# Top-two routing and token scatter moved into the rows of softmax attention

## The edit

The routing pass goes. Its choice (`choose`), its ranks (`ranks`) and its slots (`assign`) are done row by row in the attention pass, which becomes eight rows deep; the running count per expert is kept in `filled`. Each expert has a region of 8192 rows of `slotted`, so that a slot can be given before the final counts are known, and GpSimd scatters each row of `zn` straight from its buffer (`send`), two scatters ahead of the root of the second norm and two behind it. The experts' weights are loaded when the fifth row is. The experts' pass no longer scatters: it writes zeros behind the end of each region, builds a table of where each tile starts, reads that table by register for each tile, and makes weights and compact slots of the tokens beside the first tiles, which it stores at its end. Zeros in the token pass are written for the second expert layer's array alone, 5 fills instead of 12.

```diff
-FILLS = 12
+FILLS = 5
+REGION = (N + 2 * SLOTS - 1) // SLOTS * SLOTS
...
@@ softmax_attention_pass, sync
-            def step(l, a, n0, b1, b2, b3, b4):
+            def step(l, a, n0, b1, b2, b3, b4, b5):
+                if l is not None and isinstance(l.b, int) and l.b == 4:
+                    expert_weights.load(sp, io)
...
-                    sp.dma_start(io["zn"][b4.b], zn[0:TR, b4.u]).then_inc(stored[b4.u], 16)
-                    sp.dma_start(io["logits"][b4.b], logits[0:TR, b4.u]).then_inc(stored[b4.u], 16)
+                if b5 is not None:
+                    sp.wait_ge(slots_ready, b5.b + 1)
+                    sp.dma_start(io["slots"][b5.b], slots[0:TR, b5.u]).then_inc(slots_stored[b5.u], 16)
+                    sp.dma_start(io["best"][b5.b], best[0:TR, b5.u].rearrange("p n t -> p (n t)"))\
+                        .then_inc(slots_stored[b5.u], 16)
@@ tensor, in project_out at step 0
+            def ranks(r):
+                pe.wait_ge(mask_ready, r.b + 1)
+                nc.tensor.matmul(ps_low[0:TR], keep["tri"][0:TR, 0:TR], mask[0:TR], start=True, stop=True)
+                nc.tensor.matmul(ps_sum[0:TR], keep["onesb"][0:TR, 0:TR], mask[0:TR], start=True, stop=True)\
+                    .then_inc(ranks_ps, 1)
@@ gpsimd
-                for row, ln in ((b4, ln3), (a, ln1), (a, ln2)):
+            def send(r, t):
+                pool.wait_ge(slots_ready, r.b + 1)
+                for n in range(2):
+                    nc.gpsimd.indirect_dma_start(
+                        io["slotted"], bass.IndirectOffsetOnAxis(ap=slots[0:TR, r.u, 2 * t + n:2 * t + n + 1], axis=0),
+                        zn[0:TR, r.u, t, :], None).then_inc(sent[r.u], 16)
+
+                for row, ln in ((b4, ln3), (a, ln1)):
                     if row is not None:
                         inverse_root(nc, pool, ln, row.b)
+                if b5 is not None:
+                    send(b5, 0)
+                if a is not None:
+                    inverse_root(nc, pool, ln2, a.b)
+                if b5 is not None:
+                    send(b5, 1)
@@ vector
+            def choose(r, n):
+                if n == 0:
+                    dve.wait_ge(slots_stored[r.u], r.k * 32 + 32)
+                    dve.wait_ge(logits_done, r.b + 2)
+                source = logits if n == 0 else left
+                top_ = best[0:TR, r.u, n]
+                chr_.link(nc.vector.tensor_reduce(top_, source[0:TR], AX.X, ALU.max))
+                for t in range(2):
+                    chr_.of(nc.vector.scalar_tensor_tensor(work[0:TR, 0, t], source[0:TR, t], best[0:TR, r.u, n, t:t + 1],
+                                                           keep["falling"][0:TR], ALU.is_equal, ALU.mult))
+                chr_.sync()
+                chr_.link(nc.vector.tensor_reduce(first[0:TR], work[0:TR, 0], AX.X, ALU.max))
+                chr_.link(nc.vector.tensor_tensor(hot[0:TR, n], work[0:TR, 0],
+                                                  first[0:TR].unsqueeze(2).to_broadcast([TR, 2, EXPERTS]), ALU.is_equal))
+                if n == 0:
+                    chr_.link(nc.vector.scalar_tensor_tensor(left[0:TR], hot[0:TR, 0], -BIG, logits[0:TR], ALU.mult, ALU.add))
+                else:
+                    nc.vector.tensor_tensor(mask[0:TR], hot[0:TR, 0], hot[0:TR, 1], ALU.add).then_inc(mask_ready, 1)
+
+            def assign(r):
+                dve.wait_ge(ranks_ps, r.b + 1)
+                ch.link(nc.vector.tensor_tensor(filled[0:TR, 1], filled[0:TR, 0], ps_sum[0:TR, 0], ALU.add))
+                ch.link(nc.vector.tensor_tensor(rank[0:TR], filled[0:TR], ps_low[0:TR], ALU.add))
+                ch.of(nc.vector.tensor_tensor(filled[0:TR, 0], filled[0:TR, 1], ps_sum[0:TR, 1], ALU.add))
+                ch.of(nc.vector.tensor_tensor(work[0:TR], hot[0:TR], rank[0:TR].unsqueeze(1).to_broadcast([TR, 2, 2, EXPERTS]),
+                                              ALU.mult))
+                ch.link(nc.vector.tensor_reduce(slot_f[0:TR], work[0:TR], AX.X, ALU.add))
+                nc.vector.tensor_copy(slots[0:TR, r.u].rearrange("p (t n) -> p n t", n=2), slot_f[0:TR]).then_inc(slots_ready, 1)
...
                     if s == 0 and b4 is not None:
                         residual(b4)
+                    if s == 0 and b5 is not None:
+                        assign(b5)
+                    if s >= 4 and b4 is not None:
+                        choose(b4, s - 4)
@@ experts_pass, sync
+            if placed:
+                for e in range(EXPERTS):
+                    end = sp.value_load(filled[0:1, e:e + 1], min_val=0, max_val=EXPERTS * REGION)
+                    sp.dma_start(io["slotted"][bass.ds(end, SLOTS), :], zeros[:]).then_inc(ends_filled, 16)
...
+                sp.dma_start(best[0:TR].rearrange("p b n t -> p b (n t)"), io["best"].rearrange("b p c -> p b c"))\
+                    .then_inc(best_in, 16)
+                sp.dma_start(slots_i[0:TR].rearrange("p (b c) -> p b c", c=4), io["slots"].rearrange("b p c -> p b c"))\
+                    .then_inc(slots_in, 16)
+                sp.wait_ge(table_ready, 1)
+                sp.wait_ge(ends_filled, 16 * EXPERTS + 16)
...
-                    rows_ = io["slotted"][bass.ds(a.b * SLOTS, SLOTS), :]
+                return io["slotted"][bass.ds(sp.value_load(keep["tile_from"][0:1, bass.ds(r.b, 1)], min_val=0,
+                                                      max_val=EXPERTS * (REGION + SLOTS) - SLOTS), SLOTS), :]
...
+            if placed:
+                sp.wait_ge(chosen_ready, 1)
+                sp.dma_start(io["weights"].rearrange("b p c -> p b c"), chosen[0:TR].rearrange("p b t n -> p b (t n)"))\
+                    .then_inc(chosen_stored, 16)
+                sp.wait_ge(slots_ready, 1)
+                sp.dma_start(io["slots"].rearrange("b p c -> p b c"), slots_i[0:TR].rearrange("p (b c) -> p b c", c=4))\
+                    .then_inc(chosen_stored, 16)
+                sp.wait_ge(chosen_stored, 32)
```

More of the change, by code:

```diff
@@ L1488, in softmax_attention_pass @@
         znT = c.sb("znT", [DH + 1, 2, S])
-        logits = c.sb("logits", [128, 2, 2, EXPERTS])
+        logits = c.sb("logits", [128, 2, EXPERTS])
+        left = c.sb("left", [128, 2, EXPERTS])
+        work = c.sb("work", [128, 2, 2, EXPERTS])
+        hot = c.sb("hot", [128, 2, 2, EXPERTS])
+        first = c.sb("first", [128, 2])
+        mask = c.sb("mask", [128, 2, EXPERTS], BF16)
+        rank = c.sb("rank", [128, 2, EXPERTS])
+        best = c.sb("best", [128, 2, 2, 2])
+        slot_f = c.sb("slot_f", [128, 2, 2])
+        slots = c.sb("slots", [128, 2, 4], I32)
+        filled = keep["filled"]
         ln1, ln2, ln3 = (NormTiles(c, f"n{i}_") for i in range(1, 4))
@@ L1537, in softmax_attention_pass @@
         logits_done = c.sem("logits_done")
+        mask_ready = c.sem("mask_ready")
+        ranks_ps = c.sem("ranks_ps")
+        slots_ready = c.sem("slots_ready")
+        slots_stored = [c.sem(f"slots_stored{u}") for u in range(2)]
+        sent = keep["sent"]
+        routing = c.sem("routing")
+        placing = c.sem("placing")
         chain_a = c.sem("chain_a")
@@ L1699, in turn_att, with project_out @@
                 last.then_inc(attT_ps, 1)
-            def project_out(r):
+            def ranks(r):
[3 more added lines that the diff above has]
+                    .then_inc(ranks_ps, 1)
+            def project_out(r, before):
                 pe.wait_ge(attT_ready, r.b + 1)
+                if before is not None:
+                    ranks(before)
                 for t in range(2):
@@ L1719, in step @@
                         if b4 is not None:
-                            project_out(b4)
+                            project_out(b4, b5)
+                        elif b5 is not None:
+                            ranks(b5)
                     if s == 1:
@@ L1774, in _ @@
                 act.sem_inc(ax_stored[u], 16)
-                act.sem_inc(stored[u], 48)
+                act.sem_inc(stored[u], 16)
+                act.sem_inc(slots_stored[u], 32)
                 act.sem_inc(top_in[u], 16)
@@ L1949, in step @@
                     if s == 1 and b4 is not None:
+                        if not (isinstance(b4.b, int) and b4.b < 2):
+                            dve.wait_ge(sent[b4.u], b4.k * 64)
                         norm_apply(nc, dve, x2, zn[:, b4.u], ln3, b4.b).then_inc(zn_ready, 1)
@@ L2036, in place_slots @@
     ch.link(nc.vector.tensor_copy(tile_expert[0:1, 0:n], s[0:1, 16:16 + n]))
[L2039 to L2109, removed]
@@ L2143, in experts_pass @@
         w1, w2, b2, gb = weights.w1, weights.w2, weights.b2, weights.gb
-        rows_x = c.sb("rows_x", [128, 2, 2, D])
-        slots = c.sb("slots", [128, 2, 2 * choices], I32)
+        placed = source is None
+        if placed:
+            s = c.sb("s", [128, 16 + 3 * TILES2])
+            base = c.sb("base", [1, EXPERTS + 1])
+            moved = c.sb("moved", [128, EXPERTS])
+            slots_i = c.sb("slots_i", [128, B * 4], I32)
```

(45 more changed lines are left out.)

119 lines of the change are left out of this document (90 added, 29 removed).

## What the kernel has to compute

```python
x = x + o @ proj_w + proj_b                       # after softmax attention, [32, 250, 192]
h2 = _ln(x, ln2_g, ln2_b).reshape(B * S, D)       # 8000 tokens of 192
logits = h2 @ gate_w + gate_b                     # 8 experts
wts, sel = jax.lax.top_k(logits, 2)
wts = jax.nn.softmax(wts, axis=-1)
cw = (jax.nn.one_hot(sel, E) * wts[..., None]).sum(axis=1)
for e in range(E):
    he = jax.nn.gelu(h2 @ w1[e] + b1[e], approximate=False)
    res = res + cw[:, e:e + 1] * (he @ w2[e] + b2[e])
return x + res.reshape(B, S, D)
```

## The kernel as it stood

| | |
|---|---|
| median of three runs | 5010.52 us (5010.02 to 5010.67) |
| profiled execution, its own time | 4995.77 us |
| its span | 4993.9 us |
| busy, share of the span | PE 68%, DVE 53%, ACT 38%, POOL 13% |
| stretch 2200 to 2300 us (attention) | PE 94.06 us, DVE 66.61, ACT 55.77, POOL 9.98; clock 1.00 |
| stretch 2827 to 3045 us (scatter) | PE 0, DVE 0, ACT 0, POOL 152.42 us; clock 0.50 |

### Profiler output for the unedited kernel

One profiled execution on the slowest core, in us unless ns is written; L12 is line 12 of the kernel. 1 busy time (PEld: TensorE's weight loads), 2 busy tenths in 40 slices (PEclk: granted clock), 3 DMA queues, 4 the chain that ended last, 5 costly groups with the idle time before them and its releaser, 6 DMA issues. The chain is left out here.

```text
span 4993.9 us, 76866 instructions
## 1 busy us (share of the span) xinstructions
PE 3417.4 (68%) x22355; PEld 2442.5 (49%) x22356; DVE 2662.9 (53%) x5608; ACT 1874.4 (38%) x3711; POOL 673.4 (13%) x665
## 2 busy tenths in 40 slices
PE   3997888858888842999999005999956760019940
PEld 2665555533333321566665005999945650019940
DVE  3666888879999975566665201222236636102222
ACT  0111222229888852455555003555522210005520
POOL 1000000000000000010100262000036500230024
PEclk9998555555555555899999557999967665559975
DMA  3111111111101112112121432111124422221124
GB/s 128 43 46 35 37 35 37 35 28 31 32 27 32 32 43 83 56 65 73 65 73 57 120 86 61 50 50 50 51 84 129 124 89 87 40 66 50 51 87 133
DMA packets 337229, 312.43 MB, mean 63 GB/s; under 512 B 149052, under 2 KB 306219, under 8 KB 335616
## 3 DMA queue, kind: packets, MB, share of 16 engines
q1 hardware_dynamic: 294400, 255.08, 17.3%
q0 software_dynamic: 36864, 37.31, 2.8%
q10 hardware_dynamic: 5888, 19.12, 1.0%
HBM read 165.84 MB, written 144.77 MB: 62 GB/s over the span
## 5 line engine op out<-in xcount | busy, mean ns | idle before, releaser
L2301 DVE COPY experts_w1s<-weights_w 128x1158 f32 x202 | 154.5, 765 | 617.6 <-ACT experts_gT L2271 417.8
L2234 PE MATMUL experts_ps_o<-weights_w,experts_gT 128*128 x2424 | 447.6, 335 | 0.0
L2271 ACT ACTIVATE experts_gT<-experts_ps_h,experts_w1s 128x128 f32<-128x128 f32 x1212 | 334.3, 375 | 286.7 <-PE experts_ps_h L2225 286.7
L2264 ACT ACTIVATE experts_xT<-experts_ps_x,weights_gb 128x128 f32<-128x128 f32 x404 | 163.0, 454 | 743.0 <-PE experts_ps_x L2211 743.0
L2234 PEld LDWEIGHTS experts_ps_o<-weights_w,experts_gT 128*128 128x128 f32 x2424 | 388.3, 190 | 24.4
L2210 PE MATMUL experts_ps_x<-kept_ident,experts_x 128*128 128x128 f32 x202 | 56.1, 277 | 492.7 <-DMA experts_x<-slotted 490.6
L2306 DVE TENSOR_TENSOR experts_out<-experts_ps_o,weights_b 128x192 f32<-128x192 f32 x202 | 72.2, 358 | 547.8 <-PE experts_ps_o L2234 547.8
L1890 DVE TENSOR_REDUCE fattn_top<-fattn_ps_s 125x4 f32<-125x1000 f32 x192 | 230.3, 1199 | 195.9 <-PE fattn_ps_s L1617 195.6
L2221 PE MATMUL experts_ps_h<-experts_xT,experts_w1s 128*128 128x128 f32 x2424 | 306.3, 276 | 0.0
L2221 PEld LDWEIGHTS experts_ps_h<-experts_xT,experts_w1s 128*128 128x128 f32 x2424 | 289.3, 193 | 0.0
L2285 POOL DMA_INDIRECT slotted<-experts_rows_x,experts_slots x192 | 228.6, 1190 | 410.1 <-DMA experts_slots<-slots 296.0
(11 more groups left out here) (393 smaller groups left out, 7394.2 us busy)
## 6 DMA issues: line engine op xcount, KB each, us to landing
experts_x<-slotted SPq DMA_DIRECT2D x202, 96.0 KB, 1.9
slot_out<-experts_out SPq DMA_DIRECT2D x202, 96.0 KB, 1.6
slotted<-tok_zeros ACTq DMA_DIRECT2D x12, 1056.0 KB, 15.1
qk<-quant_qk SPq DMA_DIRECT2D x32, 375.0 KB
isoft_qk<-qk SPq DMA_DIRECT2D x32, 375.0 KB
hxl<-fattn_ax SPq DMA_DIRECT2D x32, 375.0 KB
fattn_cx<-hxl SPq DMA_DIRECT2D x32, 375.0 KB
weights_w<-in_w SPq DMA_DIRECT2D x16, 579.0 KB, 12.2
```

The lines of the kernel that those rows point to most:

```text
L2234: last = nc.tensor.matmul(ps_o[:, r.u, 0:D], gT[:, r.u, i, :], w2[:, bass.ds(e, 1), i, :].squeeze(1), start=(i == 0), stop=(i == HC - 1))
L2271: last = nc.scalar.activation(gT[:, r.u, i, :], ps_h[:, r.u, i % 2, at:at + SLOTS], ACT.Gelu, bias=w1s[:, r.u, W1_BIAS + i:W1_BIAS + i + 1])
```

## Expected

It took TensorE as busiest in the attention, with serial work, mostly 128 scatters, behind it. Terms -233 +20 +65 +25 -8 sum to -131, so about 4880 us, 4825 to 4950 in 8 cases of 10.

## On the chip

Faster: a run takes 2.8% less time than it did.

The changed kernel takes 4866.47 us (median of four runs, 4864.32 to 4884.29), the kernel before 5010.6 us beside it: a ratio of 0.972, 95% interval 0.9697 to 0.9743. The profiled execution has a span of 4862.3 us, 131.6 us less than the span before; the medians differ by 144.1 us, because the profiled execution of the kernel before was 14.8 us faster than its own median.

What follows compares the result with a forecast made beforehand.

Steps and rivals of the forecast that it cites:

- The serial stretch: From the attention's last logits to the experts' first tile load: 282.6 us removed, some work remaining, net -233 us.
- The remainder: Work left behind the attention: last row's choice and scatters about 15 us, change of passes 4, experts' fills, table, loads 30.
- The rows: Attention rows: added small VectorE operations and two small matmuls lengthen each by 2.1 us, +65 us over 32 rows.
- The six operations that give the slots: VectorE in an attention row: assign's six stand ahead of a reduction that starts without idle time, +1.3 us.
- the first half of the choice of experts: VectorE in an attention row: first half of choose meets a gap of 0.71 us, +0.55 us.
- the second half: VectorE in an attention row: second half of choose fits a gap, with no time added.
- The two small matmuls: Attention row: counted with the added VectorE operations in 2.1 us per row; no size of their own given.
- The load of the experts' weights: One attention row: 18 DMAs stand ahead of the small copy of maxima on the same queue, +25 us once.
- The two stores at the end: End of the experts' pass: weights and slots stored in small pieces, 9.2 us each, +20 us.
- The fills of the token pass: ScalarE's queue: seven fewer fills, of twelve in 13.73 us, -8 us.
- The strongest way to slower: GpSimd in attention rows: four scatters no longer hide, 6 us per row, 190 in all, 5070 us; slower overall 0.04.

## Afterwards

### Why the prediction was right, and which of its terms were mis-sized

The forecast was 4880 us from 5010.5; the measured time is 4866.5. The main cause is as forecast: behind the attention stood a serial stretch in which GpSimd scattered 128 times, 1.19 us each plus 0.30 and waits for loads, while all other engines stood idle. In the changed kernel these scatters run inside the attention's rows, where GpSimd has the time. With the scatter alone put back behind the attention the kernel took 5098.0 us, 1.0198 of the kernel before, and that stretch grew by 218.2 us: the whole gain and more. The stretch lost 245.0 us in all; the other 26.8 went with the routing pass.

- **The serial stretch: forecast -233, measured -245.0 us.** From the last logits to the first tile load it is 37.6 us instead of 282.6. The remainder was forecast as 49 (15 to the last scatter's landing, 4 for the change of passes, 30 for fills, table and two loads) and measured about 11, 7.5 and 19.
- **The rows: forecast 2.1 us each and +65, measured +51.5 over 31 rows.** (2.1 times 32 is 67; the forecast wrote 65.) A row in the middle of the pass grew by 1.68 us, from 22.55 to 24.23. The method held: added VectorE operations cost what they take beyond the gap in which they stand. The six operations that give the slots, without a gap behind them, were forecast at 1.3 us and cost 1.1; the first half of the choice of experts, with a gap of 0.7 us, was forecast at 0.55 and cost 0.55; the second half fitted and cost nothing visible. The two small matmuls, forecast at the remaining 0.25 or so, added nothing that shows. Of the 51.5 us, 44.6 lie before the last reduction of scores and 6.9 in the emptying of the pass behind it, where TensorE's granted clock was 0.84 in the first 30 us and 1.00 before the change. With the last three of the six operations moved to a gap, and the scatters issued behind them, the rows fell from 724.5 to 712.2 us with the same work. What the forecast didn't see is that the half microsecond of the choice has a second cover: the small copy of maxima, which TensorE needs for the next block, lands late beside the scatters. With the choice's first half moved to a gap the interval concerned fell from 4.01 to 3.76 us, with the scatters issued later as well to 3.53 (3.46 before the change), and the stretch from the first logits to the last reduction from 666.5 to 661.8 and 655.2 us.
- **The load of the experts' weights: forecast +25 once, measured +14.2** until the first logits. The mechanism is the forecast's, one row's copies standing behind 9.4 MB on the same queue, and its size was too large: the row with the load took 33.1 us instead of 18.8. With the load spread over eight rows it took 19.0. The spread load did not pay all the same: the first reduction of scores came 6 to 11 us later than in the other kernels, and in the first two rows TensorE ran at half its clock for longer (0.50 in the first 30 us, 48.1 us for the two rows, instead of 0.74 and 40.6), as it did in some kernels whose first rows had not been edited.
- **The two stores at the end: forecast +20, measured +21.5, by luck.** The forecast took 9.2 us of issue for each. Measured are 0.32 us for the first, 7.60 for the second, and then 15.5 us until they have landed and the next pass may start, which the forecast left out. The kernel before had the same three parts (0.31, 9.17 and 13.2 us); the forecast's rows show the middle one alone. From GpSimd's queue, beside the first tiles, they vanish from the end (25.6 to 5.2 us) and come back by half in the tiles (648.4 to 658.4).
- **The fills of the token pass: forecast -8.** Measured: ScalarE's first activation came at 69.62 us instead of 79.51, -9.9, and that was kept to the attention; the -13.1 there holds 3 us that vary between executions.
- **Missed altogether: the 132 tiles, forecast 0, measured +37.6 us.** The step that failed is a silent one: the forecast has no term for the tiles, and so puts the tile's address, read by register, at nothing without a reason. The tile loads are made ahead by two tiles in the buffer, but on SyncE's queue each load stands behind the wait for the output of the tile four before its own, and then lands just in time. A register read adds 0.66 us between that wait and the load, and about every second tile of the 132 waits for its load (58 waits, 0.30 us on the mean): 9.56 us for two tiles instead of 9.14. With the output's store moved one tile later, and the register reads left, the tiles took 614.4 us instead of 648.4 and the kernel 4828.2, 0.9659 of the kernel before. Another 4 us are the first tile's load, which stands behind the small pieces.

The missed +37.6 and the terms that came out better than forecast (12 at the serial stretch, 13.5 in the rows, 11 at the weights, 5 at the start) nearly cancel. That the sum of -131 stands beside a difference of -131.6 between the profiled spans is luck; the order of the terms, with the serial stretch far ahead, is not.

The strongest way to slower, that four scatters in a row no longer hide and delay the second norm's root, did not come: the root starts after 1.66 us in which GpSimd is idle, and without any scatters in them the rows took 724.3 us from the first to the last logits, with them 724.5.

### What to carry to other kernels

Serial work of an idle engine can be moved into a pipelined pass at little cost: the scatters added nothing that shows to the rows, and what they need on VectorE cost 51.5 us against the 245.0 saved. What an added operation costs there goes by the gap in which it stands and not by its amount: read for each step what ends the idle time ahead of the operation that the others wait for. A load "two tiles ahead" is only as early as the last wait ahead of it on its own queue; where that load lands just in time, an instruction added behind the wait makes the engine wait, and moving the wait took away 34.0 of 37.6 us here with the instruction left as it was. When an edit shows less than expected, look in the waits for a second cover of the same length, and take the steady rows apart from the filling and emptying of the pass, with the granted clock of each: here 8.6 us in the emptying, at half the clock, hid a gain of 4.7 us in the rows.

### What the runs showed of the hardware

- Of two loads or stores in pieces of 16 bytes issued one behind the other, the second held its queue: 64,000 bytes in 4000 pieces took 7.60 us to issue, behind one of the same size that took 0.32 (7.32 behind 0.53 for two loads, 9.17 behind 0.31 in the kernel before), while a tile of 96 KB in rows took 0.33. The two stores had landed 15.5 us after the second was issued; the tile landed 1.9 us after its issue. The Trainium skill's page "DMA: Bandwidth & Descriptors", section "Specifications", puts the least transfer for full rate at 512 bytes; the trace agrees in direction, by these times, and the sizes between were not run.
- Scatters from GpSimd's queue delayed a copy of 11.7 KB issued by SyncE. In the changed kernel TensorE waited for it 12 times in the attention, 0.18 to 0.70 us each; with the scatters behind the second norm's root, or with none in the rows, it never did. The Trainium skill's page "DMA: Bandwidth & Descriptors", section "Issuing engines are not separate DMA queues", says that DMAs of all issuing engines end on the same 16 DMA engines and interleave there; these runs agree, and so does the one with the stores moved to GpSimd's queue, which cost the tiles 10 us.
- An address read from memory into a register on SyncE's queue put the load 0.66 us later in both phases of the tile loop (1.28 for 0.62, 1.61 for 0.95).
- The scatters in the changed kernel's rows took 1.19 us on GpSimd (median of 128, most 1.61) beside a VectorE that was busy for 371.41 of 500 us, as against 1.19 with all other engines idle.
- TensorE's granted clock rose at different times in kernels with the same instructions at the start of the attention: two rows took from 39.4 us, at 0.74 in the first 30 us, to 48.5 us, at 0.50. In the first 30 us of the emptying of the pass it was 1.00 before the change, 0.84 after it, and 0.58 with the first half of the choice moved alone, where it fell some 15 us earlier.
